# Gated attention and mixture of experts on one core: expert tiles in three phases instead of one, with routing moved forward

## The diff under test

The table is worked out three times. Tiles 0 to 8 are drawn from the full tiles (128 rows) that the first two chunks fill, tiles 9 to 16 from those that three chunks fill, and tiles 17 to 38 from all four, with the partly filled ones. `given` holds how many tiles of each expert have been dealt out. There are 39 tiles as before. Ranks, places, scatter, gate and table of the later chunks are put between expert tiles, and these tiles are unrolled on the engines. In the first loop every chunk is projected, normalised and routed one to three steps sooner, chunk 1 is routed and scattered within it, and the weight groups go in pairs. The normalised rows of a chunk live in two buffers for four chunks. The eight pad stores all go from ScalarE, after tiles 12 to 15. The output stores are issued by ScalarE, not SyncE, and the sigmoid table is no longer fetched ahead of the tiles.

```diff
-W1_FIRST = {(0, 3): 2, (1, 0): 4, (1, 3): 8, (2, 0): 10, ...}
+W1_FIRST = {(0, 2): 1, (0, 3): 3, (1, 0): 5, (1, 1): 7, ..., (3, 0): 21}
+SCATTER_AFTER = {0: (2, 0, 3), 1: (2, 3, 5), 2: (2, 5, 7), 3: (2, 7, 8),
+                 8: (3, 0, 2), 9: (3, 2, 4), 10: (3, 4, 6), 11: (3, 6, 8)}
+RANKS_2, HEADS_3, ROUTER_3, RANKS_3 = 0, 1, 3, 7
+PLACES_2, TABLE_2, LOGITS_3, TOP_3, ROUTE_3, PLACES_3, TABLE_3 = 0, 2, 4, 5, 6, 8, 10
+PADS_AFTER = 12
+PHASES = ((0, 9), (9, 17), (17, ROUTED))
-        ffn_rows = [xm[:, 0], xm[:, 1], k_wide[:].rearrange("p (i w) -> p i w", w=ROW), xm[:, 0]]
+        ffn_rows = [xm[:, 0], xm[:, 1], xm[:, 0], xm[:, 1]]
...
 SyncE
-            sp.wait_ge(padded, EXPERTS * 16)
-            sp.wait_ge(tables_ready, TABLES)
-            for s in range(CB):
-                sp.wait_ge(scattered[s], BATCH * CT * TOP_K * 16)
+            sp.wait_ge(xb_ready, CHUNKS)
+            sp.wait_ge(tables_ready, 1)
+            for s in range(CB):
+                sp.wait_ge(scattered[s], CT * TOP_K * 16)
+            for i in range(PHASES[2][0] + 2):
+                if i == PHASES[1][0]:
+                    sp.wait_ge(tables_ready, 2)
+                    sp.wait_ge(scattered[0], 2 * CT * TOP_K * 16)
+                if i == PHASES[2][0]:
+                    sp.wait_ge(tables_ready, 3)
+                    sp.wait_ge(scattered[1], 2 * CT * TOP_K * 16)
+                    sp.wait_ge(padded, EXPERTS * 16)
+                if i > 1:
+                    sp.wait_ge(row_known, i - 1)
+                load(i, i % 2)
...
 GpSimd
             for i in range(ROUTED):
                 give_back(i, i % SLOTS4)
+                if i in SCATTER_AFTER:
+                    scatter(*SCATTER_AFTER[i])
...
 ScalarE
-            nc.scalar.activation(tgain_spare, neg_half[:, 0:2], ACT.Sigmoid).then_inc(table_fetched, 1)
+            for i in range(start):
+                high_part(i + 1, (i + 1) % 2)
+                gate(i, i % 2)
+                if i == HEADS_3:
+                    for m in range(KD):
+                        ffn_input(3, m)
+                if i == ROUTER_3 + 1:
+                    router_exp(3)
+                if PADS_AFTER <= i < PADS_AFTER + 4:
+                    pad(2 * i - 2 * PADS_AFTER)
+                    pad(2 * i - 2 * PADS_AFTER + 1)
...
 VectorE
+                if (c, i) == (CHUNKS - 1, 3):
+                    table(0)
...
             weigh(TILES - 1)
             residual(3, 0)
             late_rests(0)
             shift_logits(2)
             residual(3, 1)
             route_top(2)
             moments(2 * CHUNKS - 1)
             late_rests(1)
             route(2)
             late_rests(2)
             late_rests(3)
             ffn_norm(3)
...
+            for i in range(SLOTS4 * 5):
+                input_parts(i + 1, (i + 1) % SLOTS4)
+                gated(i, i % SLOTS4, i // SLOTS4 if i >= SLOTS4 else None)
+                if i == PLACES_2:
+                    read_ranks(2)
+                    places(2)
+                if i == TABLE_2:
+                    table(1)
+                if i == LOGITS_3:
+                    shift_logits(3)
+                if i == TOP_3:
+                    route_top(3)
+                if i == ROUTE_3:
+                    route(3)
+                if i == PLACES_3:
+                    read_ranks(3)
+                    places(3)
+                if i == TABLE_3:
+                    table(2)
...
 TensorE
+            for i in range(start):
+                hidden_units(i, i % 2, (i + 1, (i + 1) % 2, (i + 1) // 2 + 1))
+                if i == RANKS_2:
+                    ranks(2)
+                if i == HEADS_3:
+                    for m in range(KD):
+                        ffn_input(3, m)
+                if i == ROUTER_3:
+                    router(3)
+                if i == RANKS_3:
+                    ranks(3)
```

More of the change, by code:

```diff
@@ L78 @@
 ROUTED = (TOP_K * TOKENS + EXPERTS * (P - 1)) // P
-TABLE_PADS, TABLES = 1, 3
+PHASES = ((0, 9), (9, 17), (17, ROUTED))
+assert 9 <= -(-(2 * CHUNK * TOP_K - EXPERTS * (P - 1)) // P) and 17 <= -(-(3 * CHUNK * TOP_K - EXPERTS * (P - 1)) // P)
 SLOTS2 = 2
@@ L369, in _ @@
                 load_w1(e)
[L371 to L375, removed]
-            sp.wait_ge(padded, EXPERTS * 16)
-            sp.wait_ge(tables_ready, TABLES)
             def load(i, s):
-                row = sp.value_load(tile_row_id[0:1, bass.ds(i, 1)], min_val=0, max_val=EXPERTS * CAPACITY - P)
+                at = slice(i, i + 1) if isinstance(i, int) else bass.ds(i, 1)
@@ L381, in load @@
+                row = sp.value_load(tile_row_id[0:1, at], min_val=0, max_val=EXPERTS * CAPACITY - P)
                 sp.dma_start(xs[s], slots[bass.ds(row, P)]).then_inc(xs_loaded[s], 16)
-            first_rows = [sp.value_load(tile_row_id[0:1, i:i + 1], min_val=0, max_val=EXPERTS * CAPACITY - P) for i in range(2)]
+            sp.wait_ge(xb_ready, CHUNKS)
+            sp.wait_ge(tables_ready, 1)
             for s in range(CB):
-                sp.wait_ge(scattered[s], BATCH * CT * TOP_K * 16)
@@ L402, in fetch @@
+            with sp.Fori(PHASES[2][0] // 2 + 1, ROUTED // 2) as r:
+                for s in range(2):
+                    sp.wait_ge(row_known, r * 2 + s)
+                    load(r * 2 + s + 1, (s + 1) % 2)
             def fetch(t, q):
@@ L504, in w1_rest, with scatter @@
                                         ALU.subtract).then_inc(w1_lo_ready, 1)
-            def scatter(c, k):
+            def scatter(c, first, end):
                 pool.wait_ge(place_ready, c + 1)
-                for i in range(CT):
+                for j in range(first, end):
+                    k, i = j // CT, j % CT
                     nc.gpsimd.indirect_dma_start(slots, bass.IndirectOffsetOnAxis(place_id[:, c % CB, k, i:i + 1], 0),
@@ L545, in _ @@
                     w1_rest(W1_FIRST[c, i])
-                if i == 1 and alive(c + 2):
-                    power(c + 2)
-                if i == 2 and alive(c - 1):
+                if (c, i) in ((0, 3), (1, 2), (2, 0), (3, 1)):
+                    add_bias(((0, 3), (1, 2), (2, 0), (3, 1)).index((c, i)))
+                if (c, i) == (1, 0):
+                    blocks(1)
+                if i == 1 and alive(c - 1):
                     power(CHUNKS + c - 1)
@@ L551, in _ @@
                     fold(*FOLDS[c, i])
[L552 to L555, removed]
+                if (c, i) in ((2, 3), (3, 0)):
+                    scatter(0, 4 * (c - 2), 4 * (c - 2) + 4)
+                if (c, i) == (3, 3):
+                    scatter(1, 0, 8)
                 if (c, i) in W1_SECOND:
                     w1_rest(W1_SECOND[c, i])
[L558 to L568, removed]
+                if i == 3 and 2 <= c + 2 < CHUNKS:
+                    power(c + 2)
+            power(2 * CHUNKS - 1)
+            pool.wait_ge(w1_turned, ALL_GROUPS)
+            nc.gpsimd.memset(zeros[:, 0:PAIR_COL], 0.0).then_inc(zeros_ready, 1)
+            nc.gpsimd.memset(zeros[:, EXPERT_COL:ROW], 0.0).then_inc(zeros_ready, 1)
+            ramp(zeros[:, PAIR_COL:EXPERT_COL], [[0, 1]], base=NOWHERE, rows=0).then_inc(zeros_ready, 1)
             def give_back(i, q):
@@ L706, in _ @@
                     queries(c + 1, 0)
-                if i == 3:
-                    attn_out(t - 3)
+                if i == 3 and alive(c - 1):
+                    ffn_input(c - 1, 1)
+                if t + 1 < TILES:
+                    exps(2 * t + 3)
+                if i == 0 and alive(c - 2):
+                    router_exp(c - 2)
+                if t > 0:
+                    attn_out(t - 1)
                 if (c, i) in W1_FIRST:
                     w1_part(W1_FIRST[c, i], 5)
[L711 to L717, removed]
                 if i == 1 and alive(c + 1):
@@ L721, in _ @@
                     queries(c + 1, 1)
+                if i == 2 and alive(c - 1):
+                    ffn_input(c - 1, 0)
                 if (c, i) in W1_SECOND:
@@ L727, in late_parts @@
                     w1_part(k, late_bank(k))
-            attn_out(TILES - 2)
-            for m in range(KD):
-                ffn_input(2, m)
+            late_parts(0)
             attn_out(TILES - 1)
-            late_parts(0)
             router_exp(2)
@@ L770, in gate, with pad @@
                 nc.scalar.activation(sig[:, s], ps[:, 2 * s + 1], ACT.Sigmoid).then_inc(sig_ready, 1)
+            def pad(e):
+                row = act.value_load(pad_row_id[0:1, e:e + 1], min_val=0, max_val=EXPERTS * CAPACITY - P)
+                act.dma_start(slots[bass.ds(row, P)], zeros).then_inc(padded, 16)
+            start = PHASES[2][0] + 1
             high_part(0, 0)
-            with act.Fori(0, ROUTED // 2) as r:
+            for i in range(start):
[6 more added lines that the diff above has]
+                    router_exp(3)
+                if i == PADS_AFTER:
+                    act.wait_ge(pad_rows_known, 1)
+                    act.wait_ge(zeros_ready, 3)
```

(146 more changed lines are left out.)

306 lines of the change are left out of this document (103 added, 203 removed).

## What the kernel has to compute

```python
# x: (2, 1024, 256), context: (2, 64, 256), 16 heads of 16; 8 experts of 512 hidden units, top 2
x = x + jnp.tanh(g_xattn[0]) * cross_attention(_layernorm(x), ctx)   # causal mask over 64 keys
# mixture of experts on n = _layernorm(x)
gate_scores = softmax(einsum('btd,ed->bte', n, Wg))
topk_val, topk_idx = top_k(gate_scores, 2)
topk_val = topk_val / (topk_val.sum(-1) + EPS)
for e in range(8):
    h = einsum('btd,hd->bth', n, W1[e]) + b1[e]
    a, b = split(h, 2)
    out += ((a * sigmoid(b)) @ Wo.T + bo) * comb[..., e]
x = x + jnp.tanh(g_ffn[0]) * out
```

## Baseline

| what | before |
|---|---|
| median of 3 runs | 393.01 us (392.25 to 394.58) |
| the profiled execution, its own time | 391.58 us |
| its span from first to last instruction | 389.8 us |
| TensorE matmul busy | 322.2 us (83%) |
| VectorE busy | 217.8 us (56%) |
| ScalarE busy | 139.0 us (36%) |
| GpSimd busy | 157.1 us (40%) |
| mean granted TensorE clock | 0.904 |

### One profiled run, no edit

How to read it: one execution, slowest core, us unless ns; L and a number is a source line. 1 busy time by engine, 2 the same in 40 slices (tenths; PEclk the granted TensorE clock), 3 DMA queues, 4 the chain that set the end, 5 groups by cost and what they waited for, 6 DMA issues and landing times. The chain is left out here.

```text
span 389.8 us, 6521 instructions
## 1 busy us (share of the span) xinstructions
PE 322.2 (83%) x1638; PEld 251.1 (64%) x1639; DVE 217.8 (56%) x616; ACT 139.0 (36%) x273; POOL 157.1 (40%) x185
## 2 busy tenths in 40 slices
PE   2985998996989898947740799999999999459996
PEld 2644766764867576836630577778778778347775
DVE  2179458479376827677592144545554545236673
ACT  3353467455444635623312132223222322112221
POOL 4246644454633876556765033233323332200000
PEclk9998799998799969959555699999999999959999
DMA  5680003030300413111235143433343333067882
GB/s 160 207 283 2 2 1 109 2 108 0 109 1 2 149 68 108 44 68 68 82 111 177 44 136 105 144 117 125 125 141 126 113 110 113 4 266 214 260 257 76
DMA packets 28810, 42.25 MB, mean 108 GB/s; under 512 B 3499, under 2 KB 23415, under 8 KB 28792
## 3 DMA queue, kind: packets, MB, share of 16 engines
q1 hardware_dynamic: 22592, 27.92, 23.3%
q0 software_dynamic: 4656, 12.66, 8.6%
q10 hardware_dynamic: 1544, 1.45, 1.3%
HBM read 26.21 MB, written 17.65 MB: 112 GB/s over the span
## 5 line engine op out<-in xcount | busy, mean ns | idle before, releaser
L1491 PE MATMUL ps<-w_parts,xs_hi 128*128 x312 | 94.2, 407 | 1.2 <-DVE xs_lo L1087 1.2
L1491 PEld LDWEIGHTS ps<-w_parts,xs_hi 128*128 128x128 f32 x312 | 55.1, 190 | 13.3 <-issue 4.5
L1491 PE MATMUL ps<-w_parts,xs_lo 128*128 x156 | 49.2, 397 | 0.0
L764 ACT ACTIVATE xs_hi<-ps 128x256 fp32r<-128x256 f32 x39 | 15.0, 384 | 89.7 <-PE ps L1481 89.7
L1087 DVE TENSOR_TENSOR xs_lo<-ps,xs_hi 128x256 fp32r<-128x256 f32 x39 | 16.5, 424 | 49.7 <-ACT xs_hi L764 49.7
L503 POOL TENSOR_TENSOR w_parts<-w_copy,w_parts 128x512 fp32r<-128x512 f32 x24 | 30.5, 1279 | 30.3 <-ACT w_copy L649 30.3
L573 POOL DMA_INDIRECT routed_g<-k_wide,return_id x20 | 19.4, 972 | 51.0 <-DVE return_id L1103 48.7
L1491 PEld LDWEIGHTS ps<-w_parts,xs_lo 128*128 128x128 f32 x156 | 29.6, 189 | 6.6
L573 POOL DMA_INDIRECT routed_g<-qo_t,return_id x19 | 18.5, 972 | 37.8 <-DVE return_id L1103 37.8
L838 DVE TENSOR_REDUCE row_max<-ps 128x8 f32<-128x512 f32 x32 | 21.9, 684 | 19.3 <-PE ps L1300 18.8
L1526 PE MATMUL ps<-fwo_t,sig 128*128 128x256 f32 x128 | 31.7, 394 | 0.0
(11 more groups left out here) (192 smaller groups left out, 559.4 us busy)
## 6 DMA issues: line engine op xcount, KB each, us to landing
w_rows<-in_L_ffn_W SPq DMA_DIRECT2D x8, 1024.0 KB, 5.4
w_rows<-routed_g SPq DMA_DIRECT2D x16, 512.0 KB, 4.3
bo_wide<-routed_x SPq DMA_DIRECT2D x20, 130.0 KB, 2.1
v_blk<-routed_x SPq DMA_DIRECT2D x19, 130.0 KB, 2.1
x_all<-in_x SPq DMA_DIRECT2D x4, 512.0 KB, 7.7
out<-qo_t SPq DMA_DIRECT2D x16, 128.0 KB, 2.6
routed_x<-sig ACTq DMA_DIRECT2D x4, 130.0 KB, 2.5
routed_x<-sig SPq DMA_DIRECT2D x4, 130.0 KB, 2.8
```

The lines of the kernel that those rows point to most:

```text
L1491: last = nc.tensor.matmul(bank, xpart[:, s, d], wpart[:, bass.ds(e, 1), d, w].rearrange("p o n -> p (o n)"), start=(k == 0 and d == 0), st ...
```

## A guess before measuring

The prediction took TensorE's idle time in the bridge between attention and expert tiles as what could be won: 393 - 29 + 6 + 7 + 2, plus 0 to 4, gives 379 to 383, taken as 377 us, 8 in 10 within 364 to 389.

## On the chip

The kernel now needs 3.0% more time.

The changed kernel took 403.42 us (median of 4 runs, 403.01 to 407.79) against 392.63 us before: a ratio of 1.030, 95% interval 1.021 to 1.038. It is slower, where 377 us was forecast. Ratios and intervals leave out a run that lies more than 1.5% above the fastest of its kernel.

What follows compares the result with a forecast made beforehand.

Steps and rivals of the forecast that it cites:

- The attention loop, given 0 to 4 us: Attention loop, which takes over chunk 1's routing and the first table: 0 to 4 us added.
- The first product 16 to 18 us after the last turn: Bridge from attention to expert tiles: 16 to 18 us instead of 45, first product near 189 us, 29 us won.
- Inside the tiles some 15 us that come back: Expert tiles: 6 us of added TensorE work, 6 to 8 of stalls from tables and gate, 2 for pads.
- So I take 377: Total set below the summed 379 to 383 us, since rerouted work may let engines overlap more than counted.
- The other side: Rival: new order stretches attention loop some 15 us and late scatters hold tiles: 397 us; slower given 0.11.
- Late scatters: Part of the slower rival, in the expert tiles: scatters coming late hold tiles 9 and 17.

## Review

### Why the prediction was wrong

The main cause of the slower time is the place of GpSimd's folds of the expert rows in the new attention loop. A fold is four subtractions, 4 us in all, without which TensorE can't turn an expert's weight rows. Those of experts 2 to 5 were put into the very step in which TensorE needs them, that of expert 6 beside the routing of chunk 1 on VectorE. With nothing changed but the folds of these five experts put one step sooner, the kernel took 390.1 us and not 403.4, which is 1% below the kernel before (interval of the ratio 0.981 to 0.999). Of the 13.3 us, the profiled spans (401.3 and 388.3 us) place 11.0 in the attention loop and 3.9 in the bridge between the loop and the first expert product, with 1.9 us given back in the tiles. Only the 11.0 can be put down to the folds: the bridge was 3.6 us shorter, too, when nothing but the pad stores was moved, which come after it. The 11.0 us are about what the change lost (10.8). That it didn't win the 16 us forecast on top lies in the other two stages: together they gave 2.1 us (21.0 saved ahead of the tiles, 18.9 spent within them), where the prediction had 14 (29 and 15).

- **The attention loop, given 0 to 4 us.** This is the step that failed. The last attention row came 15.2 us later (187.6, not 172.4 us). TensorE's idle time in the loop rose from 21.6 to 32.3 us, its busy time by 4.6. Its waits for folds were 8.9 us, from none before. A wait for an attention row took 6.7 us, over half of it because VectorE was held beside a fold: four tiny additions took 4.03 us there and 0.77 us with the fold sooner, when no wait for an attention row was over 0.8 us. In a kernel that does the folds ahead of a reciprocal root, cutting this one fold down to 4 of its 255 columns took the gap from 6.8 to 3.0 us. The Trainium skill, "SBUF — State Buffer", section "Who interferes with whom", says that a VectorE instruction with two SBUF inputs contends with a GpSimd instruction that reads SBUF; these additions and this fold are such a pair, and the trace agrees. The full change had all of this in view: two weight groups in a step, and a fold of four instructions in the step of its first use. The term counted only chunk 1's routing and the first table, and no row stood behind its size. I counted the work that moved and didn't ask, engine by engine, whether each input would be there in its step.
- **The first product 16 to 18 us after the last turn (a transposition on TensorE), so near 189 us and 29 us won.** The distance was right, 16.4 us in place of 45.0. But I hung it on a turn, that of the last attention row, which I took to stay near 173 us, and it moved to 195.6. Of these 22.8 us 15.2 are the loop, and 7.6 us are work that was put between the attention row and its turn: a projection, the gate of chunk 2 and two weight groups, mostly at the lower of TensorE's two clocks (the granted clock was 0.55 from 190 to 200 us). The first product came at 212.0 us, and 21.0 us were saved behind the last row, not 29.
- **Inside the tiles some 15 us that come back (6 of TensorE's work, 6 to 8 of stalls, 2 for the pads).** The mechanism was right, the size 4 us short: 18.9 us. TensorE's gaps were 10.1 us: 5.9 behind the tables and the gate, just under the 6 to 8 forecast, and 4.2 for the pads, not 2. Its busy time rose by 8.7 us, not 6. About 3.8 us of that is chunk 3's transposes and router and the two rankings by their rows; the rest goes by elimination to matmuls at half clock behind the long gaps (two matmuls of 0.72 us took 1.22 there). With the pads stored two tiles sooner, the tiles took 132.3 in place of 137.1 us.
- **"So I take 377", 2 to 6 us below the sum of 379 to 383.** The prediction put this down to engines that overlap more than it counted. No row stood behind it, and none of the three stages came out better than its term.
- **The phases as such.** With the new attention loop and a single phase the kernel took 412.4 us, 9.0 more than with three. In that kernel the work ahead of the tiles is done one thing after the other (54.7 us), while the kernel before wove it into 45.4 us. So the 9.0 us aren't a gain over the kernel before: against that one the phases won 2.1 us net. No run has the new loop with the old, woven bridge.
- **The other side.** I named the longer attention loop, by some 15 us, as the strongest way to a slower kernel, and gave slower 0.11. The size was right and the chance too low. The 397 us put to it were still 6 us short, as the later turn and the tiles' extra cost came on top. Late scatters had no part in it: the one late row load, of tile 17, waited for a pad.

What stays open: even with the folds sooner the loop was 4.2 us longer than before, though TensorE idled less in it (19.3 against 21.6 us), so this is busy time, 6.5 us more. The half clock lies in other places from kernel to kernel, and no run separates that from the order of the steps. The bridge was 24.4 and 24.1 us in two kernels with the new loop and three phases, at clocks of 0.57 and 0.64, and 20.1 to 20.8 us at 0.75 to 0.84 in four others. So about 4 us of the differences between experiments lie there, and they go with the clock.

### What to carry to other kernels

When work is moved a step sooner in a loop over several in-order engines, list for each engine what it must deliver in that step and what stands ahead of it in its own program; an auxiliary engine's 4 us are free only if its result is wanted a step later and they hold up no other engine. Price a moved item at its new place by the gap on the bottleneck engine and by the clock behind the gap. And state a distance such as "16 us after the last turn" together with what sets its starting point, since that may move too.

### What the runs showed of the hardware

Small VectorE operations can be held for the length of GpSimd's instructions. Four additions of 128 x 8, each waiting for the one before, took 4.03 us beside the four subtractions of a fold, of about 1.0 us each, against 0.77 us without. A single operation can lose several of GpSimd's in a row: with the folds put ahead of the reciprocal root, one of 128 x 4 (0.17 us as a rule) began at 161.09 us, beside GpSimd's bias addition, and took 5.74 us, until the last of the four subtractions of a fold had ended at 166.80. VectorE's reductions and subtractions that read scores from PSUM kept 0.68 to 0.69 us throughout the changed kernel.

A busy TensorE can stay at half clock for long. Windows of the changed kernel between attention and the tiles show 9.1 and 10.0 us busy in 10, with transposes, narrow matmuls and projections, at a granted clock of 0.50 and 0.55, that is at or near the lower of the two levels (1.2 and 2.4 GHz); over the expert tiles the granted clock was 0.96.

```profile
180.00:190.00 10.00, 9.10 (x37) 8.19 (x36) 5.80 (x32) 1.90 (x3) 6.39 (x7) 0.50 0.22 77
190.00:200.00 10.00, 10.00 (x44) 9.32 (x43) 2.42 (x5) 3.92 (x10) 1.48 (x2) 0.55 0.18 58
```
